# Graph attention layer on eight cores: another set-up order, h0 kept in PSUM, row bias from PSUM, 16 warming products

## The chip, the cores and the metric

The kernel runs on the 8 cores of one Trainium2 chip as one program. Each core computes an eighth of the rows; they don't talk to one another. The time is device microseconds of the slowest core.

## What is computed

Cut to what matters, with N = 8192 nodes and 256 features:

```python
Wh = h @ W
e = Wh @ a_src + (Wh @ a_dst).T
e = jnp.where(e > 0, e, 0.2 * e)
attn = jax.nn.softmax(jnp.where(adj > 0, e, -9e15), axis=1)
h_attn = attn @ Wh
...
B, C, dt = jnp.split(Wh @ W_bcdt + b_bcdt, 3, axis=1)
Asm = jax.nn.softmax(dt + A[None, :], axis=1)
hs = Wh * (Asm * B @ abp_w + abp_b)
h_part, z = jnp.split(hs @ W_hz + b_hz, 2, axis=1)
hs = (h_part * jax.nn.silu(z) + h_part * D) @ out_w + out_b
hs = hs * (1.0 + C @ cp_w + cp_b)
...
x = layernorm(x + layernorm(g * h_attn + (1 - g) * hs + h_enh))
```

g and h_enh are two small networks over the same rows. All values are fp32.

## The kernel before

A core owns M = 1024 rows, in two groups g of 512 columns (features lie on the partitions, rows of the graph on the free axis, in blocks b of 128 features). It runs three parts: `before`, the set-up; `attend`, 64 tiles of 128 neighbours against the 1024 own rows, the long middle; `after`, the gate and both normalisations. The change touches `before` alone.

Every product of the set-up is fp32 made of three: each operand is split into a high part (rounded to fp32r, by ScalarE: `..._high`) and a low part (the difference, by VectorE, `..._low`, or by GpSimd for W_hz, out_w and u), and TensorE adds high*high, low*high and high*low. So one product `from_wh` over K = 2 blocks is six matmuls.

The set-up, in the order of its data: `project` (the own rows times W, 24 matmuls, from the transfers of W and `xt`); `wd_row` (W times a_dst, spread over the partitions in a PSUM bank); `dt` and `b_part` (two thirds of W_bcdt); `dt_turn`, a transpose; `softmax` with `maximum` ahead and `shares` behind; `a_turn`, a transpose back; `ab`, a product with B in place; `abp` (times abp_w, in true fp32); `h0` (plus abp_b, times Wh); `hz` (times W_hz, 96 matmuls over both groups and m = 0 to 3); `z_silu`, `add_D`, `u_product`; `out_part` (times out_w). Beside that, `constants` makes the folded weights of C's projection (L367), `c_weights` reads them and makes the row bias (L576), and `sc_rows`, `row_copy` make two rows of 1024 numbers, which SP stores to memory and reads back spread over the partitions (L289 to L293). VectorE besides computes the scores: for each of 64 tiles of x one multiply with a sum (`scores`, L595), which `attend` needs in full before its first tile, through an extreme over all of them.

The order is written by hand: each of the functions `tensor`, `scalar`, `vector` ends in a list of calls, and an engine works through its list in that order, waiting on semaphores that the calls name. SP's queue is a list of transfers; x is read in 16 halves of a chunk (`scan`, L268), 8 slots of them, so that the later ones wait for the scores, and from the eleventh on also stand behind the store of the two rows. The list JOBS gives PSUM banks to products in rotation over seven banks; `bank(pe, job, g, b, name, count)` makes TensorE wait for the reader of the bank's last user: semaphore `name` at `count`. `warm_up` (L333) sends TensorE products of the identity with itself ahead of all, `WARM` of them. GpSimd makes the low parts of W_hz (`low_hz`, L304), then of out_w, then of u.

The row bias, L582, is a product over 2 partitions of one element:

```python
nc.vector.tensor_scalar(c0, made("wc", 0)[:, FK:FK + 1], column("cp_b"), 1.0, ALU.add, ALU.add)
nc.vector.tensor_tensor(row_bias[:, :], ident[0:2, 1:2], c0[0:2], ALU.mult)
```

h0 takes the place of Wh in SBUF (L625), is read from there by ScalarE (`h0_high`, L518) and by VectorE (`h0_low`, L589 by way of `low`).

Of the kernel before, what the change touches and what calls it, by code (L numbers as in the profile page):

```python
# [197 lines left out]
def before(nc, d, keep, ps, sem, first, second):  # L198

    X_SLOTS, WARM = 4, 9  # L200
    SLOTS = 2 * X_SLOTS
# [119 lines left out]
    def tensor(pe):  # L321
# [130 lines left out]
        warm_up(), project(0, 0), project(1, 0), project(0, 1), project(1, 1), wd_row(), dt(0), dt_turn(0), constants(), b_part(0)  # L452
        dt(1), a_turn(0), b_part(1), dt_turn(1), abp(0), sc_rows(0), sc_rows(1), a_turn(1), hz(0, 0), abp(1), hz(0, 1), hz(0, 2), hz(0, 3), hz(1, 0)
        hz(1, 1), hz(1, 2), hz(1, 3), out_part(0, 1), out_part(0, 2), turn_extremes(), out_part(0, 3), spread_extremes(), out_part(0, 4)
        out_part(1, 1), out_part(1, 2), out_part(1, 3), out_part(1, 4)
# [1038 lines left out]
```

## Time and profile before

| | us |
|---|---|
| median of 3 runs | 334.06 |
| lowest and highest | 333.24 and 334.97 |
| the profiled execution | 334.38 |
| its span, slowest core (core 1) | 332.5 |
| TensorE busy, share of the span | 318.1 (96%) |
| VectorE busy | 298.0 (90%) |
| ScalarE busy | 231.4 (70%) |
| GpSimd busy | 41.7 (13%) |

The span runs from the first to the last instruction of a core. The page describes the slowest core; other cores were asked for in the same views. Times in all rows are us from the start of a core's span, unless marked ns. Lines such as L582 are lines of the kernel before. `DVE` is VectorE, `ACT` ScalarE, `PE` TensorE, `POOL` GpSimd, `SP` the queue of transfers. TensorE's busy time holds matmuls that overlap one another, so the starts of matmuls are a better clock than their durations.

### The profile page before, as it was taken

The page shows a single profiled execution, that of the slowest core. Times are in us where ns is not written, and L with a number is a line of the kernel's source. Part 1 is how long each engine was busy: PE and PEld are TensorE (multiplying, and loading weights), DVE is VectorE, ACT ScalarE, POOL GpSimd, SP SyncE. Part 2 cuts the span into 40 slices and gives each one's busy share as a digit, 9 for nine tenths or more (in the row PEclk, how much of TensorE's full clock was granted, in tenths as well). Part 3 has the DMA queues.
Part 4 walks back from the last instruction along what each step waited for, and adds up shares of the span by engine and source line. Part 5 has one row for each costly group of instructions (what it writes and reads, how often), then busy time and mean ns, then how long its engine had stood idle before and what let it go on. Part 6 is the DMA issues. An engine that isn't in the chain of part 4 may idle for free.

```text
span 332.5 us, 6429 instructions; the slowest of 8 cores (328.0 to 332.5 us)
## 1 busy us (share of the span) xinstructions
PE 318.1 (96%) x2283; PEld 296.3 (89%) x2283; DVE 298.0 (90%) x542; ACT 231.4 (70%) x424; POOL 41.7 (13%) x58
## 2 busy tenths in 40 slices
PE   5988999999999999999999999999999999999990
PEld 5764788799999999999999999999999889889990
DVE  1599999999999999999999999999949778797986
ACT  2677567777679777978787778866636257599762
POOL 0023029400000000000000000000000425221233
PEclk9799999999999999999999999999999999999996
DMA  6999799989998999999999997996000000000001
GB/s 165 288 309 315 182 312 322 351 311 294 289 340 242 319 351 319 326 331 291 315 319 339 327 317 241 206 265 225 0 6 0 2 0 1 3 33 2 0 34 63
DMA packets 21686, 69.42 MB, mean 209 GB/s; under 512 B 2194, under 2 KB 7314, under 8 KB 17556
## 3 DMA queue, kind: packets, MB, share of 16 engines
q1 hardware_dynamic: 21652, 68.99, 65.1%
q8 instruction: 19, 0.31, 0.4%
q14 instruction: 15, 0.12, 0.1%
HBM read 67.92 MB, written 1.06 MB: 207 GB/s over the span
## 4 chain that ended last, share of the span: by engine, by line
PE 91%; ACT 2%; DVE 2%; DMA 2%; issue 1%; POOLq 0%; POOL 0%; SPq 0%; DVEq 0%; ACTq 0%
PE ps L832 18%; PE ps L828 18%; PE ps L829 18%; PE ps L1172 3%; PE ps L1174 3%; PE ps L1173 3%; PE ps L133 3%; PE ps L134 3%; PE ps L135 3%; PE ps L1184 2%; PE ps L1197 2%; PE ps L1195 2%; PE ps L1196 2%; DMA early_xt_raw<-xt_own 2%; PE ps L432 1%
## 5 line engine op out<-in xcount | busy, mean ns | idle before, releaser
L828 PE MATMUL ps<-ring_g_hi,ring_w_hi 128*128 128x258 f32 x504 | 122.4, 281 | 0.0
L829 PE MATMUL ps<-ring_g_lo,ring_w_hi 128*128 128x256 f32 x504 | 122.2, 281 | 0.0
L870 ACT ACTIVATE ring_w_hi<-ring_m 128x1024 fp32r<-128x1024 f32 x64 | 67.8, 1059 | 40.2 <-DVE ring_m L938 21.7
L828 PEld LDWEIGHTS ps<-ring_g_hi,ring_w_hi 128*128 128x128 f32 x504 | 94.9, 188 | 0.0
L829 PEld LDWEIGHTS ps<-ring_g_lo,ring_w_hi 128*128 128x128 f32 x504 | 94.7, 188 | 0.0
L938 DVE SCALAR_TENSOR_TENSOR ring_m<-he,q_all,ring_adj 128x1024 f32<-128x1024 f32 x64 | 82.1, 1282 | 0.0
L944 DVE SCALAR_TENSOR_TENSOR ring_w_lo<-ring_m,ring_w_hi 128x1024 fp32r<-128x1024 f32 x64 | 78.2, 1222 | 0.2 <-ACT ring_w_hi L870 0.2
L832 PE MATMUL ps<-ring_g_hi,ring_w_lo 128*128 128x258 f32 x504 | 70.9, 282 | 0.0
L832 PEld LDWEIGHTS ps<-ring_g_hi,ring_w_lo 128*128 128x128 f32 x504 | 64.7, 189 | 0.1
L855 ACT ACTIVATE ring_x_in<-ring_x_in,f_all 128x256 f32<-128x256 f32 x64 | 31.9, 500 | 0.0
L1117 POOL TENSOR_SCALAR gate_rs<-gate_y_mv 128x2 f32<-128x2 f32 x8 | 2.2, 278 | 220.1 <-DVE gate_y_mv L1352 220.1
L950 DVE TENSOR_TENSOR ring_g_lo<-ring_x_in,ring_g_hi 128x512 fp32r<-128x512 f32 x32 | 22.5, 703 | 1.6 <-ACT ring_g_hi L864 1.4
L604 DVE SCALAR_TENSOR_TENSOR early_junk<-ps,early_x_sb 128x256 f32<-128x256 f32 x64 | 23.2, 419 | 0.0
L1269 ACT ACTIVATE gate_v_raw<-ps,columns_sb 128x256 f32<-128x256 f32 x32 | 16.6, 560 | 8.2 <-PE ps L1184 8.2
L864 ACT CAST ring_g_hi<-ring_x_in 128x512 fp32r<-128x512 f32 x32 | 19.8, 618 | 0.0
L1262 ACT ACTIVATE gate_y<-gate_y,gate_off,gate_rs 128x512 f32<-128x512 f32 x16 | 12.7, 809 | 7.3 <-DVE gate_off L1356 7.3
L890 ACT ACTIVATE ring_xt_slot<-ring_xt_slot 128x1024 f32<-128x1024 f32 x16 | 16.8, 1049 | 0.0
L1344 DVE TENSOR_TENSOR gate_y<-ps,ring_bias 128x512 f32<-128x512 f32 x16 | 10.9, 680 | 3.4 <-PE ps L1174 3.1
L133 PE MATMUL ps<-long_h_hi,long_W_hz_hi 128*128 128x512 f32 x32 | 12.9, 404 | 0.0
L1361 DVE TENSOR_TENSOR gate_v_lo<-gate_v_raw,gate_v_hi 128x512 fp32r<-128x512 f32 x16 | 10.9, 680 | 2.0 <-ACT gate_v_hi L1273 2.0
L134 PE MATMUL ps<-long_h_hi,long_W_hz_lo 128*128 128x512 f32 x32 | 12.5, 390 | 0.0
L135 PE MATMUL ps<-long_h_lo,long_W_hz_hi 128*128 128x512 f32 x32 | 12.5, 389 | 0.0
(224 smaller groups left out, 577.2 us busy)
## 6 DMA issues: line engine op xcount, KB each, us to landing
ring_adj<-adj_chunks SPq DMA_DIRECT2D x32, 1024.0 KB, 9.0
early_x_sb<-x_chunks SPq DMA_DIRECT2D x16, 512.0 KB, 11.3
ring_x_in<-x_chunks SPq DMA_DIRECT2D x32, 256.0 KB, 9.1
ring_xt_slot<-xt_slices SPq DMA_DIRECT2D x16, 512.0 KB, 10.1
early_xt_raw<-xt_own SPq DMA_DIRECT2D x4, 256.0 KB, 6.1
long_W_hz_raw<-W_hz SPq DMA_DIRECT2D x1, 1024.0 KB, 11.0
late_g_w_raw<-g_w SPq DMA_DIRECT2D x1, 1024.0 KB, 13.1
late_fe_w_raw<-fe_w SPq DMA_DIRECT2D x2, 512.0 KB, 10.7
```

Source lines behind the costliest of these rows:

```text
L133: nc.tensor.matmul(out, w_hi[:, k, cols], a_hi(k), start=(k == 0), stop=False)
L134: nc.tensor.matmul(out, w_lo[:, k, cols], a_hi(k), start=False, stop=False)
L135: last = nc.tensor.matmul(out, w_hi[:, k, cols], a_lo(k), start=False, stop=(k == K - 1))
L604: stt(out=junk[:, n % 2], in0=wd, scalar=1.0, in1=x_sb[:, h // 2 % X_SLOTS, h % 2 * HALF + k], op0=ALU.mult, op1=ALU.mult, accum_out=d_all ...
L828: nc.tensor.matmul(ps[:, s, 0:FE], w, g_hi[:, c % GC, k], start=begin, stop=False)
L829: nc.tensor.matmul(ps[:, s, 0:F], w, g_lo[:, c % GC, k], start=False, stop=False)
L832: last = nc.tensor.matmul(ps[:, s, 0:FE], w_lo[:, t % WS, s * P:(s + 1) * P], g_hi[:, c % GC, k], start=False, stop=False)
L855: nc.scalar.activation(g, g, ACT.Copy, scale=f_all[:, t, 0:1]).then_inc(sem["g"], 1)
L870: nc.scalar.activation(w_hi[:, t % WS], m[:, t % MS], ACT.Relu).then_inc(sem["w_hi"], 1)
L938: stt(out=m[:, t % MS], in0=r_bc, scalar=q_all[:, t:t + 1], in1=a, op0=ALU.max, op1=ALU.min).then_inc(sem["m"], 1)
L944: stt(out=w_lo[:, t % WS], in0=m[:, t % MS], scalar=0.0, in1=w_hi[:, t % WS].bitcast(F32), op0=ALU.max, op1=ALU.subtract).then_inc(sem["w_ ...
L950: nc.vector.tensor_tensor(g_lo[:, c % GC], x_in[:, c % XS], g_hi[:, c % GC, :, 0:F].bitcast(F32), ALU.subtract).then_inc(sem["g_lo"], 1)
```

## The change

Five things. The warm-up has 16 products instead of 9. W_hz is transferred behind the first half chunk of x instead of the second. The constant c0 stays in the PSUM bank of `constants`, and the row bias reads it there; the bank is therefore held until `c_weights` is done. h0 is written back into the PSUM banks of `abp`, and `h0_high` and `h0_low` read it there; the banks are held until `h0_low` is done. The lists of TensorE, ScalarE and VectorE and the rotation of the banks have another order.

```diff
-    X_SLOTS, WARM = 4, 9
+    X_SLOTS, WARM = 4, 16
...
-        scan(0), scan(1)
+        scan(0)
         weight("W_hz")
-        for h in range(2, SLOTS):
+        for h in range(1, SLOTS):
             scan(h)
         weight("out_w")
...
-            out = bank(pe, "wc", 0, 0, "sc_lo", 2)
+            out = bank(pe, "wc", 0, 0, "c_consts", 3)
...
         def h0_high(g, b):
             act.wait_ge(sem["h0"], g * FK + b + 1)
-            if g:
-                act.wait_ge(sem["h0_lo"], g * FK)
-            nc.scalar.copy(h0_hi[g][:, b], wh[:, g, b]).then_inc(sem["h0_hi"], 1)
+            nc.scalar.copy(h0_hi[g][:, b], made("abp", g, b)).then_inc(sem["h0_hi"], 1)
...
-            nc.vector.tensor_scalar(c0, made("wc", 0)[:, FK:FK + 1], column("cp_b"), 1.0, ALU.add, ALU.add).then_inc(sem["c_consts"], 1)
+            c0 = made("wc", 0)[:, FK:FK + 1]
+            nc.vector.tensor_scalar(c0, c0, column("cp_b"), 1.0, ALU.add, ALU.add).then_inc(sem["c_consts"], 1)
...
-            nc.vector.tensor_tensor(row_bias[:, :], ident[0:2, 1:2], c0[0:2], ALU.mult).then_inc(sem["c_consts"], 1)
+            nc.vector.tensor_tensor(row_bias[:, :], c0[0:2], ident[0:2, 1:2], ALU.mult).then_inc(sem["c_consts"], 1)
...
-            stt(out=wh[:, g, b], in0=made("abp", g, b), scalar=column("abp_b", b), in1=wh[:, g, b], op0=ALU.add, op1=ALU.mult).then_inc(sem["h0"], 1)
+            stt(out=made("abp", g, b), in0=made("abp", g, b), scalar=column("abp_b", b), in1=wh[:, g, b], op0=ALU.add, op1=ALU.mult).then_inc(sem["h0"], 1)
...
-            low(h0_lo[g][:, b], wh[:, g, b], h0_hi[g][:, b], "h0_hi", g * FK + b + 1, "h0_lo")
+            low(h0_lo[g][:, b], made("abp", g, b), h0_hi[g][:, b], "h0_hi", g * FK + b + 1, "h0_lo")
```

The first line of ScalarE's list and the first lines of VectorE's:

```diff
-        high_W(0), xt_high(0, 0), high_W(1), xt_high(1, 0), xt_high(0, 1), xt_high(1, 1), s_high(), wh_copy(0, 0), wh_high(0, 0), wh_copy(0, 1)
+        high_W(0), xt_high(0, 0), xt_high(1, 0), high_W(1), xt_high(0, 1), high_bcdt(2 * S), xt_high(1, 1), s_high(), wh_high(0, 0), wh_copy(0, 0)
...
-        xt_low(1, 0), low_W(1), xt_low(0, 1), dt_bias(), xt_low(1, 1), wh_low(0, 0), low_bcdt("dt", 2 * S), wh_low(0, 1), wh_low(1, 0), scores(0, 4)
+        wh_low(1, 0), wh_low(1, 1), c_weights(), low_bcdt("b", 0), maximum(0), scores(0, 4), shares(0), scores(4, 8), ab(0), maximum(1), scores(8, 11)
```

TensorE, behind the last projection (L351 to L355 are `project`, L330 `wd_row`, L372 and L373 `constants`, L133 to L135 the three kinds of a split product, here `dt` of group 0):

```order
 L353 MATMUL ps<-early_xt_hi,W_lo 128x512
 L355 MATMUL ps<-early_xt_lo,W_hi 128x512
-L330 MATMUL ps<-early_wt_sb,columns_sb 128x256 x2
+L372 MATMUL ps<-columns_sb,early_wct 128x1 x2
+L373 MATMUL ps<-columns_sb 128x1
 L133 MATMUL ps<-wh_hi,early_W_bcdt_hi 128x512
 L134 MATMUL ps<-wh_hi,early_W_bcdt_lo 128x512
```

`constants` stands in the place that `wd_row` had. The next place, the end of `dt` of group 0 (L398 is `dt_turn`, the matmuls behind it are the next product with W_bcdt):

```order
 L134 MATMUL ps<-wh_hi,early_W_bcdt_lo 128x512
 L135 MATMUL ps<-wh_lo,early_W_bcdt_hi 128x512
+L330 MATMUL ps<-early_wt_sb,columns_sb 128x256 x2
 L398 MATMUL ps<-ident,early_dta 128x128 x4
-L372 MATMUL ps<-columns_sb,early_wct 128x1 x2
-L373 MATMUL ps<-columns_sb 128x1
+L133 MATMUL ps<-wh_hi,early_W_bcdt_hi 128x512
+L134 MATMUL ps<-wh_hi,early_W_bcdt_lo 128x512
```

`wd_row` now lies between `dt` and its transpose, and what follows is `dt` of group 1, then `b_part` of both groups, then `a_turn` of group 0, the second `dt_turn` and `abp`.

VectorE around `c_weights`, before (L604 is a score, L579, L580 and L582 are `c_weights`, L620 is `ab` of group 0):

```order
L604 SCALAR_TENSOR_TENSOR early_junk,d_all<-ps,early_x_sb 128x256 x2
L579 TENSOR_SCALAR tiny<-ps,columns_sb 128x1
L580 TENSOR_TENSOR early_sc_lo<-ps,early_sc_hi 128x2
L582 TENSOR_TENSOR early_row_bias<-ident,tiny 2x1
L620 TENSOR_TENSOR early_bb<-ps,early_bb 128x512
```

and now (L578, L579 and L581 are `c_weights`, L608 is `maximum` of group 0, L603 a score):

```order
L588 TENSOR_TENSOR wh_lo<-ps,wh_hi 128x512 x2
L578 TENSOR_SCALAR ps<-ps,columns_sb 128x1
L579 TENSOR_TENSOR early_sc_lo<-ps,early_sc_hi 128x2
L581 TENSOR_TENSOR early_row_bias<-ps,ident 2x1
L588 TENSOR_TENSOR early_W_bcdt_lo<-early_W_bcdt_raw,early_W_bcdt_hi 128x2x128
L608 TENSOR_REDUCE early_st<-ps 128x4
L603 SCALAR_TENSOR_TENSOR early_junk,d_all<-ps,early_x_sb 128x256 x4
```

`c_weights` stands ahead of the maximum of group 0 and of all scores; before, it stood right ahead of `ab`, behind the first eight scores.

## Rows read from the trace of the kernel before

**Rows 1.** The first line of the page.

```profile
span 332.5 us, 6429 instructions; the slowest of 8 cores (328.0 to 332.5 us)
```

**Rows 2.** L828, cores 1 and 5: count, ns least/median/most, first and last start.

```profile
L828 PE MATMUL ps<-ring_g_hi,ring_w_hi x504: 276/281/291, 67.0 to 246.0; 128*128 128x258 f32 x168
...
L828 PE MATMUL ps<-ring_g_hi,ring_w_hi x504: 276/281/291, 62.4 to 241.5; 128*128 128x258 f32 x168
```

**Rows 3.** The same view of wd_row (L330), core 1, then core 5.

```profile
L330 PE MATMUL ps<-early_wt_sb,columns_sb x4: 377/378/379, 15.2 to 15.8; 128*128 128x256 f32 x4
...
L330 PE MATMUL ps<-early_wt_sb,columns_sb x4: 377/378/379, 12.2 to 12.8; 128*128 128x256 f32 x4
```

**Rows 4.** The same view of abp (L412), core 1, then core 5.

```profile
L412 PE MATMUL ps<-early_bb,early_abp_w x8: 591/592/667, 26.1 to 35.6; 128*128 128x512 f32 x8
...
L412 PE MATMUL ps<-early_bb,early_abp_w x8: 591/592/595, 21.7 to 30.6; 128*128 128x512 f32 x8
```

**Rows 5.** Waits of TensorE, core 1, 7 to 75 us: total, times, longest.

```profile
PE ps L412 <- issue: 1.3, 1, 1.3
PE ps L398 <- ACT early_dta L502: 0.8, 1, 0.8
```

**Rows 6.** The row bias by its line, core 1, then core 5.

```profile
L582 DVE TENSOR_TENSOR early_row_bias<-ident,tiny x1: 2268/2268/2268, 23.1 to 23.1; 2x1 f32<-2x1 f32 x1
...
L582 DVE TENSOR_TENSOR early_row_bias<-ident,tiny x1: 147/147/147, 20.1 to 20.1; 2x1 f32<-2x1 f32 x1
```

**Rows 7.** Timeline, core 1: start, duration, instruction, [idle before it].

```profile
19.48 0.48 PE L133 MATMUL ps<-wh_hi,early_W_bcdt_hi 128*128 128x512 f32 x1
...
22.36 0.61 PE L405 MATMUL ps<-ident,early_e 128*128 128x128 f32 x4
...
22.98 2.38 POOL L306 TENSOR_TENSOR long_W_hz_lo<-long_W_hz_raw,long_W_hz_hi 128x1024 fp32r<-128x1024 f32 x1 [21.48 <-ACT long_W_hz_hi L468]
...
26.24 0.41 DVE L604 SCALAR_TENSOR_TENSOR early_junk<-ps,early_x_sb 128x256 f32<-128x256 f32 x1
...
26.59 0.41 DVE L604 SCALAR_TENSOR_TENSOR early_junk<-ps,early_x_sb 128x256 f32<-128x256 f32 x1
```

**Rows 8.** Timeline, core 1, projections.

```profile
7.82 0.47 PE L351 MATMUL ps<-early_xt_hi,W_hi 128*128 128x512 f32 x1 [2.05 <-ACT early_xt_hi L484]
...
9.62 0.63 PE L351 MATMUL ps<-early_xt_hi,W_hi 128*128 128x512 f32 x1
```

**Rows 9.** Windows, core 1: length, busy by engine, granted clock, DMA share, GB/s.

```profile
9.50:10.00 0.50, 0.50 (x2) 0.41 (x2) 0.50 (x2) 0.50 (x2) 0.00 (x0) 0.50 1.00 280
```

**Rows 10.** Timeline, core 2, projections.

```profile
6.40 0.77 PE L351 MATMUL ps<-early_xt_hi,W_hi 128*128 128x512 f32 x1 [0.64 <-ACT early_xt_hi L484]
...
10.38 0.63 PE L351 MATMUL ps<-early_xt_hi,W_hi 128*128 128x512 f32 x1
```

**Rows 11.** The warming matmuls by their line, core 1 (two passes each).

```profile
L341 PE MATMUL ps<-ident x18: 421/421/579, 1.6 to 5.3; 128*128 128x128 f32 x18
```

**Rows 12.** The two transfers of W_bcdt by their line, core 1.

```profile
L263 SPq DMA_DIRECT2D early_W_bcdt_raw<-W_bcdt x2: 785/920/1055, 4.0 to 5.3; - x2
...
DMA to landing us min/median/max: 6.2/6.3/6.4
```

**Rows 13.** The transfer of abp_w by its line, core 6.

```profile
L281 SPq DMA_DIRECT2D early_abp_w<-abp_w x1: 546/546/546, 6.5 to 6.5; - x1
...
DMA to landing us min/median/max: 8.0/8.0/8.0
```

**Rows 14.** Groups by line and shape, VectorE, core 1, 0 to 66 us.

```profile
L589 DVE TENSOR_TENSOR wh_lo<-ps,wh_hi 128x512 fp32r<-128x512 f32 x4 | 2.8, 691 | 3.4 <-ACT wh_hi L488 3.0 <-ACT long_wh L492 0.2
...
L589 DVE TENSOR_TENSOR long_h_lo<-long_wh,long_h_hi 128x512 fp32r<-128x512 f32 x4 | 2.7, 687 | 0.0
```

**Rows 15.** Timeline, core 1, the first high part of a tile's weights.

```profile
65.14 1.06 ACT L870 ACTIVATE ring_w_hi<-ring_m 128x1024 fp32r<-128x1024 f32 x1 [0.23 <-issue]
```

**Rows 16.** Waits of VectorE on core 4, 15 to 66 us.

```profile
DVE early_junk L604 <- DMA early_x_sb<-x_chunks: 1.2, 2, 1.0
```

More of the change, by code:

```diff
@@ L71 @@
 POOL_LOWS = {"W_hz": 1, "out_w": 3, "u": 4}
-JOBS = [("wh", 0), ("wh", 1), ("dt", 0), ("dt_turn", 0), ("wc", 0), ("b", 0), ("dt", 1), ("a_turn", 0), ("b", 1), ("dt_turn", 1), ("abp", 0), ("sc", 0),
-        ("sc", 1), ("a_turn", 1), ("hz0", 0), ("abp", 1), ("hz1", 0), ("hz2", 0), ("hz3", 0), ("hz0", 1), ("hz1", 1), ("hz2", 1), ("hz3", 1), ("out", 0),
+JOBS = [("wh", 0), ("wh", 1), ("wc", 0), ("dt", 0), ("dt_turn", 0), ("dt", 1), ("b", 0), ("b", 1), ("a_turn", 0), ("dt_turn", 1), ("abp", 0), ("sc", 0),
+        ("sc", 1), ("hz0", 0), ("a_turn", 1), ("hz1", 0), ("abp", 1), ("hz2", 0), ("hz3", 0), ("hz0", 1), ("hz1", 1), ("hz2", 1), ("hz3", 1), ("out", 0),
         ("max", 0), ("ext", 0), ("out", 1)]
@@ L223, in before @@
     tiny = keep["tiny"]
-    c0, one = tiny[:, 0:1], tiny[:, 1:2]
+    one = tiny[:, 1:2]
     sc_hi, sc_lo, rows, row_bias = early("sc_hi", [P, FK, 2], F32R), early("sc_lo", [P, FK, 2], F32R), early("rows", [2, M]), early("row_bias", [2, 1])
@@ L411, in abp @@
             for b in range(FK):
-                nc.tensor.matmul(bank(pe, "abp", g, b, "h0", g * FK + b + 1), abp_w[:, b * P:(b + 1) * P], bb[:, g], start=True, stop=True).then_inc(sem["abp_mm"], 1)
+                nc.tensor.matmul(bank(pe, "abp", g, b, "h0_lo", g * FK + b + 1), abp_w[:, b * P:(b + 1) * P], bb[:, g], start=True, stop=True).then_inc(sem["abp_mm"], 1)
         def hz(g, m, halves=(0, 1)):
@@ L450, in spread_extremes @@
             nc.tensor.matmul(out[:, 0:2], one[0:2].broadcast_to([2, P]), both[0:2, :], start=True, stop=True).then_inc(sem["max_mm"], 1)
[L452 to L455, printed above, removed]
+        warm_up(), project(0, 0), project(1, 0), project(0, 1), project(1, 1), constants(), dt(0), wd_row(), dt_turn(0), dt(1), b_part(0), b_part(1)
+        a_turn(0), dt_turn(1), abp(0), sc_rows(0), sc_rows(1), hz(0, 0), a_turn(1), hz(0, 1), abp(1), hz(0, 2), hz(0, 3), hz(1, 0), hz(1, 1), hz(1, 2)
+        hz(1, 3), out_part(0, 1), out_part(0, 2), turn_extremes(), out_part(0, 3), spread_extremes(), out_part(0, 4), out_part(1, 1), out_part(1, 2)
+        out_part(1, 3), out_part(1, 4)
     def scalar(act):
```

22 lines of the change are left out of this document (11 added, 11 removed).

## The prediction

> **What bounds the kernel now.** I read the page's first line and the spans of the cores first: core 1 is the slowest with 332.5 us, core 5 the fastest with 328.0 [rows 1]; the profiled execution took 334.38 us, so 1.9 us lie around the span. Then the first matmul of the attention stage on each core: 67.0 on core 1, 62.4 on core 5 [rows 2]. Span less that start is 265.5 and 265.6. The reader should see that everything behind the set-up costs the same on every core, and that a microsecond of set-up is a microsecond of span. The change touches the set-up alone, so the question is when that first matmul starts on the last core.
>
> The set-up of a core falls into three stretches. (a) Until the last projection is done: wd_row starts right behind it, at 15.2 on core 1 and 12.2 on core 5 [rows 3]; I call this moment E. (b) From E to the first product of abp: 26.1 - 15.2 = 10.9 on core 1, 21.7 - 12.2 = 9.5 on core 5 [rows 3, 4]. (c) From there to the attention: 67.0 - 26.1 = 40.9 and 62.4 - 21.7 = 40.7. So core 1 loses 3.0 us in (a), 1.4 in (b), next to nothing in (c).
>
> In (b) the waits of TensorE name two stalls: 1.3 us ahead of abp and 0.8 ahead of dt_turn [rows 5]. The first is VectorE's: ab(0), which abp needs, is queued behind the row bias, an operation on two rows of one element that took 2268 ns on core 1 and 147 on core 5 [rows 6]. GpSimd's low part of W_hz began at 22.98, ahead of it, and ended at 25.36 [rows 7]; on core 5 the row bias came just ahead of the GpSimd operation. Both operands of the row bias lie in SBUF, and I take it that it waited for GpSimd; the scores, which read PSUM and SBUF, go on at a pitch of 0.35 beside GpSimd's second part of W_hz, from 26.10 [rows 7].
>
> In (a) core 1's matmuls of 512 columns take 0.63 us from 9.62 on, against 0.47 for the first at 7.82 [rows 8]; the granted clock reads 0.50 there [rows 9], 1.2 instead of 2.4 GHz, for seven or eight of them. At full pace they start 0.235 apart (12 in 2.8 us, below), at half pace 0.43. Ahead of the fall TensorE had sat idle for 2.05 us, until 7.82 [rows 8]. On core 2 the record gives no fall, but from 6.40 its matmuls run at half pace too, still at 10.38 with 0.63 us each [rows 10], behind a warming that ended 0.64 before. Two cores of eight lost some 1.6 to 1.9 us so (8 or 9 matmuls at 0.2 more each), and core 1 is the slowest.
>
> **The change, part by part.**
>
> *Warming, 9 to 16 products.* Nine products are 18 passes, which began from 1.6 to 5.3, 0.22 us apart, 421 ns long [rows 11]; that is the half pace, though the clock's row has no entry so early. Fourteen more at the half pace end at 1.6 + 32 x 0.213 = 8.4. If the clock rises on the way, at 5.7 as on core 5, whose projections start at 5.4 and are soon at full pace, 12.5 passes go at half of 0.213 and warming ends at 7.1. Bounds: 7.1 to 8.4. The 24 projection matmuls need 24 x 0.235 = 5.6 us at full pace, so E is at least 12.7 to 14.0. For core 1, whose x came late, the idle stretch goes and E falls from 15.2 to about 13.5; cores that began at 5.4 lose up to a microsecond, which is hidden as long as they don't become the last.
>
> *xt_high(1,1) behind the high part of W_dt.* On ScalarE the conversion of the last slice of x now waits for W_dt's transfer, issued at 4.0 and landed after 6.2 or more [rows 12], at 10.2; with 0.4 for W_dt, 0.6 for the slice, 0.2 for a_src, then VectorE's low part at 0.7, xt_lo(1,1) is there at about 12.2, and E is at least 12.2 + 5 x 0.235 = 13.4. That puts all cores near one another: E 13.2 to 14.0.
>
> *constants() ahead of dt(0).* It costs 0.6 where it now stands. It waits for abp_w besides, which on core 6 was issued at 6.5 and took 8.0 [rows 13]: 14.5. There it counts as E = 14.5. The others have it by 13.4, no cost.
>
> *Stretch (b), new order.* Constants 0.6, dt(0) 1.4, wd_row 0.9, dt_turn(0) 0.45, then dt(1), b(0), b(1): 18 matmuls, at the pace of the 12 between 19.48 and 22.36 [rows 7] 4.3; a_turn(0) 0.4, dt_turn(1) 0.45. Sum 8.5. wd_row fills the 0.8 us in which dt_turn waited for dt's copy. VectorE's side: maximum(0) ends at E + 4.4, four scores at the pitch of 0.35 [rows 7] run under the exponentials, shares 0.85, four scores 1.4: E + 8.0. ab(0) then waits for a_turn(0) at E + 8.1, takes 0.7, and abp starts at E + 8.8. Against core 1's 10.9 that is 2.1 less; 1.4 of it is the row bias, now ahead of GpSimd's first operation by four microseconds (c_weights at E + 2.9, W_hz's high part not before E + 7.2). If GpSimd caught it all the same the gain would be 0.7; that is the lower bound.
>
> *h0 in PSUM.* The four h0_low read PSUM instead of SBUF. The nearest rows: a low part from PSUM takes 691 ns, from SBUF 687 [rows 14]. I take no cost, 0.02 us as the upper bound. What it spares shows in the new order only: low_out and the first u_low now run on GpSimd at about E + 21 to E + 26, and h0_low(1,0) falls at E + 24; with two operands in SBUF it would wait up to 2.4 us. The banks of abp are held until h0_low is done; their next users (hz of group 1 onwards) come 2 us or more later.
> The Trainium skill's VectorE: DVE Perf Modes (the table of op costs) charges 62 cycles more for a PSUM source, 65 ns at 0.96 GHz: by it the four cost 0.26 us more, an estimate. The trace's 4 ns speak against it, and I go by them.
>
> *W_hz one transfer earlier.* Half a megabyte less lies ahead of it, but its conversion starts at E + 7.2, and even where it stood it did not hold up ScalarE: nothing. The second half chunk of x lands a megabyte later, near 19.5 as I place it; tile 4 is wanted at E + 6.6, some 20. A slack of half a microsecond, and 0.5 as the upper bound of the cost.
>
> *Stretch (c).* TensorE has the same instructions, 40.7 to 40.9. VectorE becomes the question. The scores end about a microsecond later relative to TensorE than before, as none are done ahead of E + 4.4: some E + 39.7. Before, w_hi of the first tile began at 65.14 and took 1.06 [rows 15], 0.8 ahead of its matmul. I find it ready at E + 49.7, and TensorE at E + 8.8 + 40.8 = E + 49.6. So I add 0.2.
>
> *The stop of SP's queue for the rows.* row_copy(1) moves behind a z_silu and an add_D: E + 17.6 instead of E + 16.4. SP issues no further x until it is stored. On core 4 VectorE starved 1.2 us for x in that stretch [rows 16], on core 1 not at all. Tile 40 is wanted 1.2 us later too (E + 29.5 against E + 27), so I take no change; bounds 0 and 1.2.
>
> **Sum.** The last core has E between 13.6 (core 2's kind) and 14.5 (core 6's); with 14.2 the attention starts at 14.2 + 8.8 + 40.8 + 0.2 = 64.0, 3.0 ahead of 67.0. 334.38 - 3.0 = 331.4 us. The median of the runs, 334.06, lies 0.3 under the profiled one; the after-state keeps less that varies, so I leave 331.4.
>
> **The rivals.** What a measurement here can tell from no change is 0.5%, 1.7 us: under 332.4 is faster.
> *1. VectorE takes over.* It has no idle time from E + 4.4 to the first weight. A late half chunk (0.5) or a starving like core 4's (1.2) on any one of eight cores goes to the end in full: 331.4 + 1.3 = 332.7. For it: core 4 starved. Against it: stretch (c) shows no such loss on cores 1 and 5.
> *2. The change does only half of what it says.* Warming holds TensorE until 8.4 and the clock still falls or rises late on one core, so (a) keeps its 15.2; only (b) gains: 334.4 - 1.3 = 333.1. For it: core 2 was slow behind a warming with a gap of only 0.64 us.
> *3. Slower: the clock.* If a core stays at the half pace to the end of its projections, all 24 cost 0.43 from 8.4 on: E = 8.4 + 10.3 = 18.7, attention at 68.5, 335.9 us. It decides from 15 slow matmuls on (15 x 0.2 eats the 3.0). Against it: no core ran more than 9 or 10 slow, and here they come behind more work, not less.
>
> **How the numbers follow.** Forecast 0.62 (own range 330.3 to 332.3), rival 1 0.20, rival 2 0.12, rival 3 0.06. Faster takes the forecast and a part of rival 1 whose loss is small (0.06): 0.68. Same: the rest of rival 1 and most of rival 2: 0.25. Slower: rival 3 and a remainder: 0.07. The range: low end E = 13.3 on the last core, 330.3; high end rival 2's 333.1 and the scatter of the runs (0.9 to the top): up to 333.2 leaves out less than 2 in 10.
>
> **What would show it.** The row bias at 150 ns on every core; no wait over 0.5 us ahead of abp; abp at E + 8.8; granted clock 1.00 from 8 us on with matmuls 0.23 apart on every core; attention's first matmul on the last core at 63.3 to 64.6; span less that start still 265.6. It is wrong if the last core's E stays over 15, if VectorE's first weight ends after TensorE's last out product by over half a microsecond, or if 265.6 doesn't hold, as it would if the first adjacency chunks came late.

## The result and the profile after

The changed kernel took 333.36 us (median of 21 runs), the kernel before 334.06 in the same series. In 7 of those 21 runs, and in most runs of several experiments, one or both dies had a granted clock of 0.91 or less and the run took 348 us or more, so everything below is read from runs, or else from cores, at full clock, 0.98 and over. There the medians are 332.70 (14 runs) and 334.04 (20 runs, without one of 356.63); the ratio of the means is 0.9965, 95% interval 0.9949 to 0.9981. So the kernel is faster by 1.2 to 1.3 us, which is less than the 0.5% that the prediction had called the least that can be told from no change, and less than half of the 3.0 that it had forecast. The median of all 21 lies 0.16 us above the upper end of its range, the one at full clock inside it.

The page's first line of the changed kernel, and the start of its chain of waits, answer to [rows 1]:

```profile
span 331.5 us, 6457 instructions; the slowest of 8 cores (328.3 to 331.5 us)
...
PE 81%; DVE 7%; DMA 6%; issue 3%; ACT 1%; SPq 1%; POOLq 0%; POOL 0%; DVEq 0%; ACTq 0%
PE ps L831 18%; PE ps L827 18%; PE ps L828 18%; DMA early_x_sb<-x_chunks 4%; PE ps L1171 3%; PE ps L1173 3%; PE ps L1172 3%; DVE early_junk L603 3%; PE ps L1183 2%; DMA early_W_bcdt_raw<-W_bcdt 2%; PE ps L1194 2%; PE ps L1196 2%; PE ps L1195 2%; PE ps L133 1%; PE ps L134 1%
```

Transfers of x stand in the chain that ended last with 4% of the span. Now the slowest core is core 5, and the usual core looks like core 0. The first attention matmuls on core 5, then on core 0, beside [rows 2]:

```profile
L827 PE MATMUL ps<-ring_g_hi,ring_w_hi x504: 276/281/291, 65.9 to 245.0; 128*128 128x258 f32 x168
...
L827 PE MATMUL ps<-ring_g_hi,ring_w_hi x504: 276/281/294, 62.8 to 241.8; 128*128 128x258 f32 x168
```

(The changed kernel has one line less here, so its L827 is L828 of the kernel before.) 331.5 - 65.9 and 328.3 - 62.8 are 265.6 and 265.5: a microsecond of set-up is still one of span. Seven cores begin between 62.8 and 64.2, the eighth at 65.9. E is now the start of `constants` (L372), here core 5 and core 2; then abp (L412) and the row bias (L581) on core 5 and core 4, against [rows 3, 4, 6]:

```profile
L372 PE MATMUL ps<-columns_sb,early_wct x4: 165/250/250, 13.2 to 13.5; 128*128 128x1 f32 x4
...
L372 PE MATMUL ps<-columns_sb,early_wct x4: 165/250/251, 13.6 to 13.9; 128*128 128x1 f32 x4
...
L412 PE MATMUL ps<-early_bb,early_abp_w x8: 591/592/667, 22.3 to 34.2; 128*128 128x512 f32 x8
...
L581 DVE TENSOR_TENSOR early_row_bias<-ps,ident x1: 145/145/145, 16.2 to 16.2; 2x1 f32<-2x1 f32 x1
...
L581 DVE TENSOR_TENSOR early_row_bias<-ps,ident x1: 146/146/146, 16.2 to 16.2; 2x1 f32<-2x1 f32 x1
```

These are the two ends of the eight cores: E lies within 13.2 to 13.6 where it had been 12.2 to 15.2. Stretch (b) is 22.3 - 13.2 = 9.1 on core 5, and 9.1 or 9.2 on every core. So (a) and (b) did what the forecast said. Stretch (c) is 62.8 - 22.4 = 40.4 on core 0 (and on 3, 4 and 7), but 41.2 on core 1, 41.5 on cores 2 and 6, and on core 5, from 22.33 to 65.86, 43.5. All that is missing is there. The waits on core 5 from 15 us on (total, times, longest), of VectorE, TensorE and SP:

```profile
DVE early_junk L603 <- DMA early_x_sb<-x_chunks: 3.4, 3, 1.4
...
PE ps L444 <- DVE loc L658: 2.0, 1, 2.0
PE ps L432 <- DVE long_sz L632: 0.7, 1, 0.7
...
SPq L290 <- ACT early_rows L497: 9.2, 1, 9.2
SPq L292 <- DMA rows<-early_rows: 3.5, 1, 3.5
```

Read from the last to the first: SP stands 9.2 us until ScalarE has made the two rows, 3.5 more until they are stored; later VectorE's scores wait three times for x, 3.4 us together ([rows 16] had two waits, 1.2 together); then TensorE waits 2.0 for the extreme over the scores (L658) and 0.7 for a product of u. 2.7 of the 3.1 us by which core 5 starts the attention later than core 0 are these two waits; core 0 has neither. SP's timeline on core 5, then core 0 (start, duration):

```profile
30.98 0.32 SPq L290 DMA_DIRECT2D rows<-early_rows  x1
34.79 0.35 SPq L292 DMA_DIRECT2D s_bc<-rows  x1
...
35.66 4.46 SPq L270 DMA_DIRECT2D early_x_sb<-x_chunks  x6
...
31.08 0.32 SPq L290 DMA_DIRECT2D rows<-early_rows  x1
32.69 0.35 SPq L292 DMA_DIRECT2D s_bc<-rows  x1
...
33.55 5.15 SPq L270 DMA_DIRECT2D early_x_sb<-x_chunks  x6
```

The half chunk before was issued by 21.81 on core 5 (21.90 on core 0), so no x is sent for 13.9 us there, against 11.7 on core 0. What the transfers did meanwhile, by windows (the last two numbers are the DMA share and GB/s), core 5, then core 0:

```profile
31.00:36.00 5.00, 5.00 (x20) 3.42 (x19) 5.00 (x20) 3.19 (x5) 1.81 (x1) 1.00 0.28 108
36.00:40.00 4.00, 4.00 (x19) 3.32 (x18) 4.00 (x15) 3.02 (x6) 3.11 (x3) 1.00 0.83 146
...
31.00:36.00 5.00, 5.00 (x20) 3.46 (x19) 5.00 (x22) 3.14 (x6) 1.71 (x1) 1.00 0.58 167
36.00:40.00 4.00, 4.00 (x20) 3.30 (x19) 4.00 (x15) 3.03 (x6) 3.20 (x3) 1.00 1.00 352
```

The queue runs dry: 0.28 of the DMA time used on core 5 against 0.58, and from 18 to 31 us it was 0.98 on core 5 and 1.01 on core 0. What is not sent then can't be caught up, so x comes late for the rest of the scores. VectorE's timeline on core 5 shows where (start, duration, [idle before]):

```profile
43.62 0.42 DVE L603 SCALAR_TENSOR_TENSOR early_junk<-ps,early_x_sb 128x256 f32<-128x256 f32 x1 [1.37 <-DMA early_x_sb<-x_chunks]
...
47.88 0.42 DVE L603 SCALAR_TENSOR_TENSOR early_junk<-ps,early_x_sb 128x256 f32<-128x256 f32 x1 [0.75 <-DMA early_x_sb<-x_chunks]
...
50.67 0.42 DVE L603 SCALAR_TENSOR_TENSOR early_junk<-ps,early_x_sb 128x256 f32<-128x256 f32 x1 [1.33 <-DMA early_x_sb<-x_chunks]
```

**Main theory, from here on.** VectorE has next to no slack behind E + 4.4, so most of what it waits for x goes to the end, on whichever of eight cores the stop of SP's queue is longest. **Rivals:** the late x comes from the order or amount of transfers (W_hz earlier), not from the stop; the 16 products or h0 in PSUM cost something.

### The profile page after: what moved, and what is told of

It is laid out like the page before. It is cut to its first block, busy times and chain, and to the rows that moved or that the text cites. A ratio compares the mean times of both kernels' runs of the same rounds, so it can differ in the third digit from the quotient of the medians.

```text
span 331.5 us, 6457 instructions; the slowest of 8 cores (328.3 to 331.5 us)
## 1 busy us (share of the span) xinstructions
PE 317.7 (96%) x2297; PEld 296.0 (89%) x2297; DVE 296.0 (89%) x542; ACT 231.8 (70%) x424; POOL 41.8 (13%) x58
## 4 chain that ended last, share of the span: by engine, by line
PE 81%; DVE 7%; DMA 6%; issue 3%; ACT 1%; SPq 1%; POOLq 0%; POOL 0%; DVEq 0%; ACTq 0%
PE ps L831 18%; PE ps L827 18%; PE ps L828 18%; DMA early_x_sb<-x_chunks 4%; PE ps L1171 3%; PE ps L1173 3%; PE ps L1172 3%; DVE early_junk L603 3%; PE ps L1183 2%; DMA early_W_bcdt_raw<-W_bcdt 2%; PE ps L1194 2%; PE ps L1196 2%; PE ps L1195 2%; PE ps L133 1%; PE ps L134 1%
## 5 line engine op out<-in xcount | busy, mean ns | idle before, releaser
L827 PE MATMUL ps<-ring_g_hi,ring_w_hi 128*128 128x258 f32 x504 | 122.4, 281 | 0.0
L828 PE MATMUL ps<-ring_g_lo,ring_w_hi 128*128 128x256 f32 x504 | 122.2, 281 | 0.0
L869 ACT ACTIVATE ring_w_hi<-ring_m 128x1024 fp32r<-128x1024 f32 x64 | 67.8, 1059 | 40.3 <-PE ps L831 20.2
L827 PEld LDWEIGHTS ps<-ring_g_hi,ring_w_hi 128*128 128x128 f32 x504 | 94.9, 188 | 0.0
L828 PEld LDWEIGHTS ps<-ring_g_lo,ring_w_hi 128*128 128x128 f32 x504 | 94.7, 188 | 0.0
L603 DVE SCALAR_TENSOR_TENSOR early_junk<-ps,early_x_sb 128x256 f32<-128x256 f32 x64 | 23.4, 421 | 3.4 <-DMA early_x_sb<-x_chunks 3.4
L1261 ACT ACTIVATE gate_y<-gate_y,gate_off,gate_rs 128x512 f32<-128x512 f32 x16 | 12.6, 808 | 7.3 <-DVE gate_off L1355 7.3
L1343 DVE TENSOR_TENSOR gate_y<-ps,ring_bias 128x512 f32<-128x512 f32 x16 | 10.9, 681 | 3.4 <-PE ps L1173 3.1
L314 POOL TENSOR_TENSOR long_u_lo<-long_sz,early_u_hi 128x512 fp32r<-128x512 f32 x8 | 11.1, 1400 | 16.9 <-ACT early_u_hi L476 16.8
L133 PE MATMUL ps<-long_h_hi,long_W_hz_hi 128*128 128x512 f32 x32 | 13.0, 407 | 0.0
L1360 DVE TENSOR_TENSOR gate_v_lo<-gate_v_raw,gate_v_hi 128x512 fp32r<-128x512 f32 x16 | 10.9, 681 | 2.1 <-ACT gate_v_hi L1272 2.0
L135 PE MATMUL ps<-long_h_lo,long_W_hz_hi 128*128 128x512 f32 x32 | 12.5, 390 | 0.0
## 6 DMA issues: line engine op xcount, KB each, us to landing
early_x_sb<-x_chunks SPq DMA_DIRECT2D x16, 512.0 KB, 13.3
```

The lines of the kernel that those rows point to most:

```text
L603: stt(out=junk[:, n % 2], in0=wd, scalar=1.0, in1=x_sb[:, h // 2 % X_SLOTS, h % 2 * HALF + k], op0=ALU.mult, op1=ALU.mult, accum_out=d_all ...
L827: nc.tensor.matmul(ps[:, s, 0:FE], w, g_hi[:, c % GC, k], start=begin, stop=False)
L828: nc.tensor.matmul(ps[:, s, 0:F], w, g_lo[:, c % GC, k], start=False, stop=False)
L869: nc.scalar.activation(w_hi[:, t % WS], m[:, t % MS], ACT.Relu).then_inc(sem["w_hi"], 1)
```

## The experiments

Each is an edit of the changed kernel (names with `a`) or of the kernel before (`b`). The digit 9 in a name means that the kernel has 9 warming products. In the table, (c) is read in the profiled run, from abp to the first attention matmul, on its cores at full clock; the medians are of the runs at full clock, and where there was none the field is empty. The experiments were timed in groups, each with the kernel before beside it on the same chip; its median stands in the next column, so the ratios are to be compared, and medians only within a group.

| kernel | (c), us | cores waiting for x in (c), us | median, us | the kernel before beside it | ratio to before |
|---|---|---|---|---|---|
| before | 40.3 to 41.9 | 3 of 8, up to 1.2 | 334.04 | | 1 |
| changed | 40.4 to 43.5 | 5 of 8, up to 3.4 | 332.70 | 334.04 | 0.9965 [0.9949, 0.9981] |
| a_again | 40.4 to 44.0 | 5 of 8, up to 2.3 | 332.74 | 334.21 | 0.9959 [0.9933, 0.9986] |
| a_rows_later | 40.4 to 40.9 | 3 of 6, up to 0.9 | | | |
| a_rows_twice | 41.2 to 45.1 | 6 of 6, up to 3.9 | | | |
| a_warm9 | 40.4 to 44.8 | 3 of 8, up to 2.7 | 332.43 | 333.74 | 0.9958 [0.9938, 0.9978] |
| a_h0_sbuf | 40.6 to 42.4 | 3 of 6, up to 1.6 | | | |
| a9_rows_gpsimd | 40.4 | none | 332.50 | 335.07 | 0.9929 [0.9902, 0.9956] |
| a12_rows_gpsimd | 40.4 | none | 331.16 | 334.21 | 0.9922 [0.9894, 0.9950] |
| a16_rows_gpsimd | 40.4 | none | 331.42 | 334.21 | 0.9919 [0.9894, 0.9944] |
| a9_rows_gpsimd_h0sbuf | 40.6 to 42.8 | none | 333.98 (3 runs) | 335.07 | 0.9974 [0.9930, 1.0017] |
| b_bias_psum | 40.3 to 44.6 | 5 of 8, up to 1.8 | 332.94 | 333.78 | 0.9976 [0.9948, 1.0005] |
| b_rows_later | 40.9 | 1 of 8, 0.4 | 334.30 | 333.78 | 1.0004 [0.9984, 1.0024] |
| b9_rows_gpsimd | 43.1 to 46.1 | none | 340.84 | 335.07 | 1.0148 [1.0115, 1.0182] |
| b9_bias_rows_gpsimd | 42.4 to 44.6 | none | 339.14 | 335.07 | 1.0108 [1.0065, 1.0152] |
| b9_bias_rows_gpsimd2 | 40.2 to 40.4 | 1 of 8, 1.2 | 332.08 | 334.21 | 0.9932 [0.9905, 0.9958] |

In the expectations below, "this call" is such a group, and "the first kernel of this call" is a9_rows_gpsimd.

### The stop of SP's queue

**a_rows_later**, the rows stored three half chunks of x later:

```diff
-            if h == SLOTS + 2:
+            if h == SLOTS + 5:
```

> The changed kernel, with the store and the two spread loads of the rows three half chunks of x later in SP's queue (behind the thirteenth half instead of the tenth). Theory, starving: the last core of the changed kernel is late (331.5 us of span against 328.3 for an undisturbed one) because SP sends no x while the rows are stored, and VectorE, without slack in the new order, runs out of x for up to 3.4 us. Then VectorE waits for x under 0.3 us on every core, all spans lie at 328.0 to 328.8, and the time is 330.3 to 331.0, ratio to before 0.989 to 0.991. Rival, order: VectorE's new list is late by itself. Then spans of 329 to 332 stay and the time is 333 as for the changed kernel. Rival, memory: x is late because eight cores load at once. Then VectorE still waits 1 to 3 us for x on some cores, at other tiles.

Its six cores at full clock span 328.3 to 329.3 (24 in all timed runs: mean 328.8, one at 333.7; the changed kernel's 150 have a mean of 329.3). (c) fell to 40.4 to 40.9. SP now waits 0.3 us for ScalarE's rows, where it had been 9.2, but the store takes 6.0 to 7.2 us, as it lies behind x in the queue, so x still pauses once and three cores wait 0.7 to 0.9, more than the 0.3 I had expected.

**a_rows_twice**, the same two rows stored and awaited twice:

```diff
                 sp.wait_ge(sem["rows_stored"], 16)
+                sp.dma_start(d["rows"], rows[:, :]).then_inc(sem["rows_stored"], 16)
+                sp.wait_ge(sem["rows_stored"], 32)
```

> The changed kernel, with the store of the rows made and awaited twice, so that the suspected wait in SP's queue is doubled (1.3 to 3.5 us more ahead of the eleventh half of x). Theory, starving: VectorE waits 1.5 us more for x on every core, cores that had no wait now have one of about 1, and the time rises by 1.5 to 3.5 us, to 335 to 337. Rivals, order and memory: no change, 333 to 334.

The second store adds 1.1 to 1.2 us of stop, and now all six cores at full clock wait for x, 0.9 to 3.9 us, with (c) 41.2 to 45.1 and spans of 329.4 to 332.6; in all timed runs its 32 cores at full clock have a mean of 330.4, 1.0 over the changed kernel's. More stop, more loss.

**b_rows_later**, the edit of a_rows_later in the kernel before:

> The kernel before, with the rows three half chunks of x later in SP's queue, and nothing else. Theory, starving: before has 1.4 us of slack through the row bias and TensorE's gap, so only cores with a long store gain (core 4 lost 1.1 us of its span in the profile of before), and the slowest core is mostly one that lost time to the clock or to the bias: ratio 0.997 to 1.000. Rival, memory: no change, 1.000.

Nothing to gain there, 1.0004: (c) is 40.9 on all eight cores, the row bias stays late (stretch (b) 10.9 on all), and the last core is again one with a late E, 15.3. What this kernel hides, the changed one doesn't.

**a_rows_pool** (16 products), then with 9, 12 and 16 **a9_rows_gpsimd, a12_rows_gpsimd, a16_rows_gpsimd**: the lines that store and fetch the rows leave SP's list and go into GpSimd's:

```diff
-        low_hz(0), low_hz(1), low_out()
+        low_hz(0), low_hz(1)
+        pool.wait_ge(sem["rows_made"], GROUPS)
+        nc.gpsimd.dma_start(d["rows"], rows[:, :]).then_inc(sem["rows_stored"], 16)
+        low_out()
+        pool.wait_ge(sem["rows_stored"], 16)
...
```

> The changed kernel, but the two rows are stored and read back by GpSimd's queue, so SP's queue of x never stops for them. Main theory (VectorE starves for x behind SP's stop): no wait of a score for a transfer on any core; the attention's first matmul at E + 49.6 to 49.8 on every core (62.8 to 63.5), where the changed kernel had up to 66.0; undisturbed cores span 328.0 to 329.0 us, none over 329.5. That is 331 us for the slowest core, 0.990 to 0.993 of the time of the kernel before. Rival (the late half chunks come from the order or the amount of the transfers, not from the stop): waits of 0.9 to 3 us for x stay on some cores and their attention begins at 64 or later. Rival (GpSimd's own transfers slow VectorE or themselves): the two rows land later than VectorE wants them (about 56), and it waits there.

> The changed kernel with 9 warming products and the two rows stored and read back by GpSimd's queue. Main theory (what the prediction missed is VectorE starving behind SP's stop, on whichever core stores slowly): no score waits for x, the attention begins at E + 49.5 to 49.8 on every core, so the spread of E with 9 products (12.6 to 14.6) is what is left: cores span 327.5 to 329.9, slowest 330.0 or below, median 330.2 to 331.6 us, ratio 0.988 to 0.993; the changed kernel has 0.9965. Rival (the stop costs nothing in the mean, the clock of the warming decides): 332 to 333.5 us, ratio 0.995 to 0.998.

> The changed kernel with 12 warming products and the two rows on GpSimd's queue. Stretch (c) 40.5 on every core. If E is set by the warming: E 13.0 to 13.9 on every core, slowest core span 329.2 or below, median 330.8 to 332.0 us. If 12 don't differ from 9: E up to 14.3 and now and then a core at 331 to 332, median 332.3 to 332.7.

> The changed kernel with its 16 warming products and the two rows on GpSimd's queue, once more. E 13.0 to 13.7 and stretch (c) 40.5 on every core at full clock, these cores span 328.0 to 329.1; undisturbed runs 330.3 to 331.3 us. Against a_again this is what the stop of SP's queue costs: 1.3 to 2.5 us. Rival (the stop is not it): within 0.5 us of a_again.

> The changed kernel, unchanged, beside the kernels of this call, so that they can be compared with it on one chip. 332.3 to 333.6 us, ratio 0.993 to 0.998 to the kernel before; waits of a score for x of 0.9 to 3.5 us on two to five of the eight cores, stretch (c) longer than 40.5 by about that, less up to 0.3.

With SP free, no score waits for x on any core, and (c) is 40.4 on all 24 cores of the last three. With 16 products the cores of the profiled execution span 328.1 to 328.8 us. Its windows on core 5:

```profile
31.00:36.00 5.00, 5.00 (x20) 3.45 (x19) 5.00 (x22) 3.14 (x6) 2.45 (x2) 1.00 0.99 303
36.00:40.00 4.00, 4.00 (x20) 3.30 (x19) 4.00 (x15) 3.02 (x6) 2.37 (x4) 1.00 1.02 315
```

The DMA share is 0.99 where it had been 0.28. The five runs at full clock took 330.97 to 331.75 us against 332.24 to 334.56 of the changed kernel as it is on the same chip: 331.42 against 332.74 in the middle, 1.3 us for the stop. W_hz is as early here as in the changed kernel, the products are 16 and h0 is in PSUM, so the rivals that x was late through the order of transfers, or that the products or h0 cost the time, fall with this kernel. a_rows_pool is the same kernel on another chip: (c) is equal there on all eight cores too (46.5, at a clock of 0.90), and its 16 timed cores at full clock span at most 329.0. With 9 products the ratio, 0.9929, is what was expected, the 332.50 is more than the 330.2 to 331.6 that were; the kernel before is slower on that chip as well.

### The warming

**a_warm9**, the changed kernel with `WARM = 9`, and **b_warm16**, the kernel before with 16:

> The changed kernel with 9 warming products instead of 16. If warming is what brought the cores together: constants() starts (E) between 12.2 and 15.2 again, at least one core of eight later than 14.0 with matmuls at the half pace, and the slowest undisturbed core loses 0.5 to 1.5 us against the changed kernel. If the late slice of x (xt_high behind W_dt's high part) sets E: E is 13.2 to 13.7 on nearly every core as with 16, and the time is the same within 0.3%.

> The kernel before with 16 warming products, nothing else. If warming alone brings the cores together: E (the start of wd_row) 13.0 to 14.2 on every core, no matmul of the projections at the half pace behind 9 us, stretches (b) and (c) as before (10.9 or 9.5, and 40.8); slowest core 0.3 to 1.5 us faster than before, ratio 0.996 to 0.999. Rival: E spreads from 12 to 15 as before, ratio 1.000.

With 9 products E spreads over 12.6 to 14.6, with 16 over 13.2 to 13.6 (but 12.8 to 14.3 in a_again). The time is the same, 0.9958 against 0.9965: the core with the latest E (14.6, attention at 64.3) wasn't the last; core 1, E 12.6, waited 2.7 us for x and began at 66.5. b_warm16 has E at 12.5 to 13.7 on all cores and no timed core at full clock over 331.5 us (24 of them; of the 122 of the kernel before beside it 13 are over that, up to 333.3), at much the same mean (330.8 and 330.5). That fits a shorter tail, but 24 cores are too few to show it. Without the stop, 9, 12 and 16 gave 0.9929, 0.9922, 0.9919: the order is the expected one, but each interval reaches 0.8 us or more to either side. So no share of the warming shows in the time, and it isn't settled.

### The row bias and the order

**b_bias_psum**, the kernel before with the constant and the row bias alone changed (the bank hold of `constants`, L370, and the lines of `c_weights`):

> The kernel before, with the constant c0 and the row bias from PSUM alone; the order, h0, W_hz and the warming are those of before. Theory, starving: the row bias takes 0.15 us on every core instead of 2.27 on six of eight, abp starts 9.5 to 9.7 us behind the last projection, but the eleventh half of x is wanted 1.4 to 2.1 us sooner while the rows come only 1.3 sooner, so part of the gain is lost again on cores with a long store: ratio 0.996 to 0.999. Rival, order: before's order has slack, so the 1.3 us come out in full, ratio 0.996.

Stretch (b) is 9.4 or 9.5 on every core. The 1.4 us come from this edit alone, in the old order. But the rows are ready sooner, their store lies behind x and takes 4.1 to 5.9 us on five cores, four cores wait 1.6 to 1.8 for x and (c) reaches 44.6: the same trade, ratio 0.9976. So it isn't the new order alone that brings the stop out.

**b9_rows_gpsimd, b9_bias_rows_gpsimd**: GpSimd's queue for the rows in the kernel before, without and with that edit.

> The kernel before with the two rows on GpSimd's queue, nothing else. In the kernel before the stop of SP's queue was mostly hidden (waits for x of 0.6 to 1.6 us on five cores, no loss in stretch (c) on core 5), and the cores that stop longest are those whose row bias was quick. Theory: (c) 40.5 to 40.8 on every core, (b) 10.9 or 9.5 as before; 0 to 0.8 us faster than before, ratio 0.997 to 1.000. Rival (the stop costs before as much as after): ratio 0.991 to 0.995.

> The kernel before, its own order, with the row bias from PSUM and the two rows on GpSimd's queue; nothing else. If the row bias and the stop of SP's queue are all there is to gain: stretch (b) 9.4 to 9.5 and (c) 40.5 to 41.0 on every core, E 12.2 to 16.0 as before, median 331.5 to 332.8 us, ratio 0.991 to 0.996, and what separates it from the first kernel of this call is the worth of the new order (E - some 1 us on the late cores, stretch (b) 0.4). If the new order is the gain: 333 us or more.

Both are slower, 1.0148 and 1.0108, through my own placement of the read-back. In this order ScalarE makes out_w's high part late; in b9_rows_gpsimd, core 1, GpSimd's low_out began at 46.45 and the rows were fetched behind it, at 48.80. VectorE's waits there:

```profile
DVE hs L638 <- DMA long_c<-rows: 3.7, 1, 3.7
DVE he L679 <- DMA s_bc<-rows: 0.9, 1, 0.9
```

**b9_bias_rows_gpsimd2** fetches them ahead of low_out.

> The kernel before, its own order and 9 products, with the row bias from PSUM and the two rows on GpSimd's queue, read back ahead of the low part of out_w this time (in b9_bias_rows_gpsimd they stood behind it, and it starts only at 48 us in this order, so that VectorE waited 1.5 to 3.7 us for the rows). Stretch (b) 9.4 to 9.5, (c) 40.5 to 41.0 on every core, no wait for the rows; E 12.2 to 16.0. Median 331.5 to 333.0 us. If the new order of the changed kernel is worth nothing besides, this equals a9_rows_gpsimd's 0.993; if it is worth the late E and stretch (b), it is 0.5 to 1.5 us slower than that.

332.08 us, 0.9932: the old order with two edits is 0.1% behind the new one's 0.9919 (0.7 us by the medians), less than either interval. So two edits of the old order bring nearly all that the whole change brings without the stop. (c) is 40.2 to 40.4, on core 6 too, where a score waited 1.2 us for x: this order has that much room. What the order still gives shows in (b): on cores 0, 1 and 3 it was 11.6 to 12.0 here, since an early score waits for x ahead of `ab`; core 3, at 15.88:

```profile
15.88 0.42 DVE L605 SCALAR_TENSOR_TENSOR early_junk<-ps,early_x_sb 128x256 f32<-128x256 f32 x1 [1.24 <-DMA early_x_sb<-x_chunks]
```

In the new order no score stands there, and (b) is 9.1 to 9.5 on every core at full clock of every kernel that has it.

### h0 in PSUM

**a_h0_sbuf** and **a9_rows_gpsimd_h0sbuf** put h0 back into SBUF, in the changed kernel and in a9_rows_gpsimd:

```diff
-            nc.scalar.copy(h0_hi[g][:, b], made("abp", g, b)).then_inc(sem["h0_hi"], 1)
+            if g:
+                act.wait_ge(sem["h0_lo"], g * FK)
+            nc.scalar.copy(h0_hi[g][:, b], wh[:, g, b]).then_inc(sem["h0_hi"], 1)
...
-            low(h0_lo[g][:, b], made("abp", g, b), h0_hi[g][:, b], "h0_hi", g * FK + b + 1, "h0_lo")
+            low(h0_lo[g][:, b], wh[:, g, b], h0_hi[g][:, b], "h0_hi", g * FK + b + 1, "h0_lo")
```

> The changed kernel with h0 in SBUF again, as the kernel before has it. Theory that h0 in PSUM is what lets the new order run beside GpSimd: the low part of h0 of group 1, block 0 (at 37.3, two operands in SBUF) meets GpSimd's low part of u (36.6 to 39.2) and takes 1 to 2.5 us instead of 0.69; VectorE has no slack, so the attention begins 0.3 to 2 us later on every core that did not wait for x, 63.3 to 65. Rival (no clash, the pair of operands does not matter): all four low parts of h0 at 0.69, attention at E + 49.6, time the same within 0.2%.

> As the first kernel of this call, but h0 in SBUF as the kernel before has it. From the earlier look: the low parts of h0 take 0.91, 0.68, 1.18, 0.68 us beside GpSimd instead of four times 0.69, 0.7 us more of VectorE. If VectorE has no slack: 0.3 to 0.7 us slower than the first kernel of this call on every core. If TensorE hides it: the same within 0.2 us.

In a_h0_sbuf two of the four low parts took longer, 0.91 and 1.18 instead of 0.69, and (c) grew by 0.2, to 40.6, on cores that had x in time, of the 0.7 that VectorE lost. In a9_rows_gpsimd_h0sbuf, where the rows' transfers on its queue put GpSimd's low part of u later, one low part took 3.21 us and (c) rose to 42.4 to 42.8 on seven cores, far more than the 0.3 to 0.7 expected, 0.9974 against 0.9929; on the eighth the operations missed one another, and (c) is 40.6. The low part and its neighbour on GpSimd, core 0:

```profile
39.82 3.21 DVE L590 TENSOR_TENSOR long_h_lo<-long_wh,long_h_hi 128x512 fp32r<-128x512 f32 x1
...
39.95 2.53 POOL L308 TENSOR_TENSOR long_u_lo<-long_sz,early_u_hi 128x512 fp32r<-128x512 f32 x2
```

0.69 + 2.53 = 3.22: VectorE stood for both of GpSimd's operations. So h0 in PSUM is worth between 0.2 and 2.4 us of (c) in this order, by where GpSimd's work falls.

## Why the prediction was wrong

- **Metric and stretch (a), (b): right.** Span less start 265.5 and 265.6 (said 265.6); E 13.2 to 13.6 (said 13.2 to 14.0, with 14.5 for a late abp_w, which did not happen); abp at E + 9.1 (said 8.8; TensorE still waits 0.4 ahead of L412); row bias 145 to 148 ns; attention at E + 9.1 + 40.4 = E + 49.5 on cores that had x (said E + 49.8 with the 0.2 added for VectorE, which was not needed there).
- **h0 in PSUM at no cost: right.** The four low parts take 684 to 692 ns on cores 0 and 5. (By the Trainium skill's VectorE: DVE Perf Modes, in the cycle table of its section on the TRN2 errata, they would take 65 ns more than from SBUF, an estimate from its 62 cycles. From SBUF they took 687 ns [rows 14], so the trace speaks against it, as before.) That it spares a meeting with GpSimd was right as well; the place was u's low part, at 36.6 to 39.2, not out_w's.
- **W_hz earlier, nothing: right** as far as the waits show; no score waits for the second half chunk. It wasn't tried by itself.
- **The failed step is "The stop of SP's queue for the rows": "Tile 40 is wanted 1.2 us later too (E + 29.5 against E + 27), so I take no change; bounds 0 and 1.2".** Measured, in (c): 0 on four cores, 0.8 to 1.1 on three, 3.1 on one, and 1.3 us in the median of the slowest core (a_again against a16_rows_gpsimd). The term had a reason, and the reason was a misreading (nor are its two moments 1.2 apart). In the kernel before, tile 40 (the first of the eleventh half chunk) is scored at E + 30.7 on core 1, and at E + 29.0 on core 5, whose row bias was short, nowhere at E + 27. Core 1, where E is 15.2, the store of the rows, then the product of u ahead of the tile and the tile:

```profile
31.66 0.32 SPq L290 DMA_DIRECT2D rows<-early_rows  x1
...
45.27 0.75 DVE L633 SCALAR_TENSOR_TENSOR long_sz<-ps,columns_sb,long_sz 128x512 f32<-128x512 f32 x1
45.93 0.42 DVE L604 SCALAR_TENSOR_TENSOR early_junk<-ps,early_x_sb 128x256 f32<-128x256 f32 x1
```

In the changed kernel it is wanted at E + 29.0. Core 0, where E is 13.3 and nothing waited:

```profile
42.26 0.42 DVE L603 SCALAR_TENSOR_TENSOR early_junk<-ps,early_x_sb 128x256 f32<-128x256 f32 x1
```

On core 5, with E at 13.2, it could have started at 43.62 - 1.37 = 42.25. So relative to E the tile is wanted 1.7 us sooner, while the rows are stored 1.3 later (30.98 - 13.2 = 17.8 against 31.66 - 15.2 = 16.5). So three microseconds of room are gone between the two, where the prediction had taken no change. The stop as such did not grow: the store takes 1.3 to 3.5 us, and 1.2 to 6.2 in the kernel before.

- **What a wait costs was passed over too.** In the kernel before, waits for x of 1.0 and 0.7 on cores 5 and 7 left (c) at 40.7 and 40.8; core 4, with 1.2, had 41.9 - its first attention matmul at 65.7, its abp at 23.7 - and was not the last only because its E was early. I had taken (c) from cores 1 and 5 and written that no such loss showed. In the new order VectorE works nearly without a gap from E + 4.4, and of a wait only some 0.1 to 0.5 is absorbed: 0.9 cost 0.8 and 1.5 cost 1.1 in the changed kernel, 0.7 and 0.9 cost 0.3 and 0.5 in a_rows_later.
- **Rival 1** (332.7, chance 0.20) named what happened, and its time is the median at full clock, 332.70. Its chance was too low: a core with a stop or landing that is a microsecond worse is rare for one core, but the time is that of the worst of eight. In all five profiled executions that have SP's stop at its place in the new order (changed, a_again, a_warm9, a_rows_twice, a_h0_sbuf) some core lost 1.8 us or more in (c), in four of them 3.1 or more, over the 40.4 (40.6 in a_h0_sbuf) of a core that had x.
- Its price, 0.5 or 1.2 on one core, was too small for the worst core of these executions (3.1 to 4.7, a_h0_sbuf apart); that it fits the median of the runs is partly luck. One reason is that a starved VectorE can cost twice. Core 5 of a_again waited 2.3 us for x and lost 3.6 in (c). Its windows (length, busy time of PE, PEld, DVE, ACT, POOL with counts, granted clock, DMA share, GB/s):

```profile
55.00:56.00 1.00, 0.00 (x0) 0.00 (x0) 0.96 (x8) 0.00 (x0) 0.00 (x0) 1.00 1.00 354
56.00:57.00 1.00, 0.65 (x2) 0.57 (x3) 0.96 (x4) 0.00 (x0) 0.00 (x0) 0.71 1.00 369
57.00:58.00 1.00, 1.00 (x4) 0.79 (x3) 0.96 (x3) 0.96 (x2) 0.29 (x1) 0.50 0.94 317
58.00:59.00 1.00, 1.00 (x4) 0.53 (x2) 0.07 (x1) 0.99 (x2) 0.99 (x1) 0.50 0.92 336
```

TensorE stood for 1.90 us ahead of L444, and behind that the clock was 0.50, 1.2 GHz, for nearly 3 us: the out products start 0.43 apart (57.01, 57.44, 57.87) instead of 0.23. The same fall followed waits of 2.0 us on core 1 of a_warm9 and core 0 of a_rows_twice; on core 5 of the changed kernel and core 3 of a_rows_twice a wait of 2.0 was followed by none.

- **Rivals 2 and 3** didn't come: no core of the changed kernel was late at E.
- **The sum without that step comes out, partly by luck.** a16_rows_gpsimd is the changed kernel less SP's stop, and it took 331.42 where the sum had given 331.4. But its last core began the attention at 63.2, where the sum had 64.0: E was 13.7 and not 14.2, (b) 9.1 and not 8.8, (c) 40.4 and not 40.8, and the 0.2 for VectorE did not come.

What stays open: why one core's store takes 3.5 us and another's 1.3 at the same moment, with the queue as empty; which core starves, as the store's length alone does not order them (2.1 us on core 4 of the changed kernel without a wait for x, 1.3 on core 2 of a_again with 1.2); when the clock falls behind a wait of 2 us and when not; what the earlier W_hz and the new order are worth by themselves; and how much more than 9 products bring.

## What to carry to other kernels

When an order is packed tighter, a queue that could stop before can't any more: measure each stop as a stretch in which its transfers run dry (the DMA share by windows), read from the trace when the first thing behind it is wanted, and take the room of the engine behind it core by core, as the time is that of the worst core. A transfer that waits for a computed value belongs on a queue with nothing urgent behind it. And price a stall of TensorE with the half clock that may follow.
